# A four-layer graph network on one core: where VectorE weighs and scores in the second layer's edge loop

## The chip, the cores and the metric

The kernel runs on one core of a Trainium2 chip. The metric is the device time of one execution in microseconds (us); lower is better. The engines are TensorE (PE), VectorE (DVE), ScalarE (ACT), GpSimd (POOL) and SyncE (SP), which here only issues DMAs. Each engine runs its own instructions in the order in which they are written, and engines wait for one another on semaphores.

## The reference

3125 nodes of 128 features and 100000 edges sorted by their target pass through four graph layers, each with a residual and a layer norm. The change is in the second one, an attention layer with 4 relations and 4 heads of 32 features. Cut to its edges:

```python
for r in range(R):                                  # R = 4 relations
    mask = (edge_type == r)[:, None]
    h = (x @ W[r]).reshape(N, H, D)                 # H = 4 heads, D = 32
    e = leaky_relu(e_src + e_dst, 0.2)              # scores of an edge, from h[src], h[dst]
    e_max = maximum(segment_max(where(mask, e, -1e30), dst), 0.0)
    e_exp = where(mask, exp(e - e_max[dst]), 0.0)
    e_sum = segment_sum(e_exp, dst)
    alpha = e_exp / (e_sum[dst] + 1e-08)
    out += segment_sum(alpha[:, :, None] * h[src], dst).reshape(N, H * D)
```

## The kernel before

Each of the 128 partitions (lanes) holds 784 consecutive edges. They are worked through in 56 **halves** of 14 edges a lane; four halves make one turn of a loop (`RING` = 4, `LOOPS` = 14), and half n means the n-th of the 56, counted from 0. In a running state of 4 x 128 sums, 16 sums of exponentials and 16 maxima a lane, each edge adds its weighted features; the state after every edge is stored to DRAM (`rows1`), 14 states of 544 floats a lane and half. All of it is in `layer1_edges` (layers are counted from 0 in the code). What each engine does for a half:

- **GpSimd** fetches the features of the 14 edges by 14 indirect DMAs (L1408) into one of four buffers (`feat`), as soon as the buffer's features of four halves ago have been read (`masked`, `direct`).
- **VectorE, scores** (`score`, six steps): step 0 spreads the target's scores along the lane (L1526), step 1 adds those that came with the fetched features (L1530, waits for the fetch: `landed`), step 2 is the leaky part (L1532), steps 3 to 5 are the running maxima, forth and back, and the gap to them (L1283, L1285, L1286).
- **ScalarE** takes the exponential of the gaps (`exponentials`, L1461).
- **VectorE, weights** (`weigh`, two steps): one reduces the exponentials over relations (L1544), the other multiplies the features by them in place (L1548).
- **ScalarE** sets the weighted features of eleven edges apart by relation (`set_apart`, 44 instructions, L1470) and counts `masked`; VectorE does the last three edges itself (`weigh_apart`, L1553) and counts `direct`.
- **VectorE, sums** (`add_up`): three instructions carry the old state over (L1568, L1571, L1572), and 14 chained sums (L1579) write the 14 states into one of two buffers `rows`. The first eight read their addend from SBUF (`arena`), the last six from PSUM.
- **ScalarE** puts the sums of exponentials and the maxima into the same buffer (`fill`, L1433 and L1434), and **SyncE** stores it (L1387).

Everything is written out by hand. In `add_up` of half n, VectorE puts steps of other halves between the 14 sums: in the kernel before, the six score steps of half n + 2 behind the first six sums, and its two weight steps behind the last two.

In ScalarE's `turn` for half n, behind the eleven edges set apart, stand these lines; the score that is held for is step 0 of half n + 2, whose last column `turn_scores` copies on for the next half:

```python
if k + AHEAD1 < RING or not last:
    spread_keeps(*half(i, k + AHEAD1))
    hold(eng, scored, SCORES1 * nth(i, k + AHEAD1 - 1) + 2)
    turn_scores(*half(i, k + AHEAD1), ed[(k + AHEAD1 - 1) % 2][:, :, HALF])
stage_keeps(*half(i, k + 1))
eng.wait_ge(rows_free, nth(i, k) + 1)
fill((k - 1) % RING)
```

So the columns of half n - 1 are filled behind that hold. SyncE holds for the sums and for `filled`, issues the store, holds until it is stored and counts `rows_free`; `add_up` begins with a wait for that count, by which the store of half n - 1 must have ended before half n + 1 may begin:

```python
eng.wait_ge(rows_free, nth(i, k) + 2)
```

Of the kernel before, what the change touches and what calls it, by code (L numbers as in the profile page):

```python
# [18 lines left out]
HALF = 14  # L19
# [6 lines left out]
RING = 4  # L26
LOOPS = T // (RING * HALF)
# [64 lines left out]
def hold(eng, sem, value):  # L92

    eng.wait_ge(sem, value)
    eng.nop(nofuse=True)
# [1192 lines left out]

SCORES1 = 3 + 3
AHEAD1 = 3  # L1290
OLD1 = 3
SUMS1 = OLD1 + HALF
DIRECT = 3
# [3 lines left out]
WEIGHED1 = 2  # L1297


def layer1_edges(nc, m, I):  # L1300
# [5 lines left out]
    with phase(nc, "layer1_edges") as sem:  # L1306
# [30 lines left out]
        exped, hot_made, masked, filled = sem("exponentials"), sem("relations_staged"), sem("features_apart"), sem("state_columns_filled")  # L1337
# [10 lines left out]
        def half(i, k):  # L1348

            return (i + k // RING, k % RING)  # L1350
# [21 lines left out]
        with nc.Block() as block:  # L1372
# [39 lines left out]
            def _(eng):  # L1412
# [27 lines left out]
                eng.wait_ge(begun, 10)  # L1440
                for k in range(AHEAD1):
                    spread_keeps(0, k)
# [29 lines left out]
                def turn(i, last):  # L1472
                    for k in range(RING):
# [7 lines left out]
                        hold(eng, summed, sums_before(i, k))  # L1481
# [5 lines that stand above are left out]
# [12 lines left out]
            @block.vector  # L1499
            def _(eng):  # L1500
                f = Steps(eng, begun)
                for keeps_of in all_keeps:
                    f.put(eng.memset(keeps_of, 0.0))
                for h in range(2):
                    f.put(eng.memset(resets[h], -BIG))
                    f.put(eng.memset(sums[h], 0.0))
                f.put(eng.memset(e[:, :, 0:1], -BIG))
                f.put(eng.memset(top[RING - 1], -BIG))
                eng.wait_ge(begun, 10)
                eng.engine_nop().then_inc(carried, 1)  # L1510
                eng.engine_nop().then_inc(rows_free, 3)
                eng.engine_nop().then_inc(scored, 1)
                eng.engine_nop().then_inc(weighed, RING * WEIGHED1)
                eng.engine_nop().then_inc(summed, SUMS1)

                f.then(eng.memset(rows[1][:, HALF - 1, :], 0.0))

                def score(i, k, step):

                    now = e[:, :, 1:COLS]  # L1520
                    eng.wait_ge(scored, SCORES1 * nth(i, k) + step + 1)
                    if step == 0:
                        eng.wait_ge(ed_turned, 2 * nth(i, k) + 2)
                        eng.wait_ge(all_kept, nth(i, k) + 1)
                        ed_cols = ed[k % 2].rearrange("p a t -> p (a t)")
                        ins = eng.tensor_tensor_scan(ed_cols, all_keeps[k], ed_cols, 0.0, ALU.mult, ALU.add)  # L1526
                    elif step == 1:
                        eng.wait_ge(landed[k], 16 * HALF * (i + 1))
                        eng.wait_ge(marks, nth(i, k) + 1)
                        ins = eng.tensor_tensor(now, feat[k][:, :, D:HS].rearrange("p t a -> p a t"), ed[k % 2][:, :, 1:COLS], ALU.add)  # L1530
                    elif step == 2:
                        ins = eng.scalar_tensor_tensor(out=now, in0=now, scalar=0.2, in1=now, op0=ALU.mult, op1=ALU.max)  # L1532
                    else:
                        if step == 3:
                            eng.wait_ge(carried, nth(i, k) + 1)
                        ins = maxima_step(eng, step - 2, resets[k % 2], e, fwd, top[k], gap[k % 2])
                    ins.then_inc(scored, 1)

                def weigh(i, k, step):


                    if step == 0:
                        eng.wait_ge(exped, nth(i, k) + 1)
                        eng.tensor_reduce(weight[k % 2], ex[k % 2][:, :, 1:APART + 1].rearrange("p (r a) t -> p t a r", a=H1), AX.X, ALU.add).then_inc(weighed, 1)  # L1544
                    else:
                        eng.wait_ge(weighed, weighed_before(i, k) + 1)
                        by_head = feat[k][:, 0:APART, 0:D].rearrange("p t (a d) -> p t a d", d=D1)
                        eng.tensor_tensor(by_head, by_head, spread(weight[k % 2], 3, [P, APART, H1, D1]), ALU.mult).then_inc(weighed, 1)  # L1548

                def weigh_apart(i, k):  # L1550

                    for t in range(APART, HALF):
                        ins = eng.tensor_tensor(apart[t].rearrange("p (r a d) -> p r a d", a=H1, d=D1),  # L1553
                                                spread(feat[k][:, t, 0:D].rearrange("p (a d) -> p a d", d=D1), 1, [P, REL, H1, D1]),
                                                spread(ex[k % 2][:, :, t + 1].rearrange("p (r a) -> p r a", a=H1), 3, [P, REL, H1, D1]), ALU.mult)
                        ins.then_inc(direct, 1)

                def add_up(i, k, scores=True):


                    v = LoopSteps(eng, summed, sums_before(i, k))
                    h = k % 2
                    row, before = rows[h], rows[1 - h][:, HALF - 1, :]

                    eng.wait_ge(rows_free, nth(i, k) + 2)
                    eng.wait_ge(kept, nth(i, k) + 1)
                    eng.wait_ge(all_kept, nth(i, k) + 1)
                    v.put(eng.tensor_tensor(old.rearrange("p (a d) -> p a d", d=D1), before[:, 0:SUM].rearrange("p (a d) -> p a d", d=D1),  # L1568
                                            ex[h][:, :, 0:1].broadcast_to([P, RH, D1]), ALU.mult))
                    v.wait()  # L1570
                    v.then(eng.tensor_tensor(ex[h][:, :, 0], ex[h][:, :, 0], sums[1 - h][:, :, HALF], ALU.mult))  # L1571
                    v.put(eng.tensor_tensor_scan(sums[h].rearrange("p a t -> p (a t)"), all_keeps[k], ex[h].rearrange("p a t -> p (a t)"), 0.0, ALU.mult, ALU.add))  # L1572
                    for j in range(HALF):
                        if j < APART:
                            eng.wait_ge(masked, masked_before(i, k) + REL * (j + 1))
                        elif j == APART:
                            eng.wait_ge(direct, DIRECT * (RING + nth(i, k) + 1))
                        v.wait()
                        v.put(eng.scalar_tensor_tensor(out=row[:, j, 0:SUM], in0=row[:, j - 1, 0:SUM] if j else old, scalar=keeps[h][:, j:j + 1],  # L1579
                                                       in1=apart[j], op0=ALU.mult, op1=ALU.add))  # L1580
                        if scores and j < SCORES1:
                            score(*half(i, k + 2), j)
                        if j == 1:
                            weigh_apart(i, k)
                        if scores and j >= HALF - 2:
                            weigh(*half(i, k + 2), j - (HALF - 2))
                    v.wait()
                    assert v.n == SUMS1

                for k in range(2):  # L1590
                    for step in range(SCORES1):
                        score(0, k, step)
                for k in range(2):
                    for step in range(WEIGHED1):
                        weigh(0, k, step)
                for k in range(RING):
                    add_up(0, k)
                with eng.Fori(1, LOOPS - 1) as i:
                    for k in range(RING):
                        add_up(i, k)  # L1600
                for k in range(RING):
                    add_up(LOOPS - 1, k, scores=k + 2 < RING)

                eng.wait_ge(filled, 2 * nth(LOOPS, 0) + 2)
                f.then(eng.tensor_copy(m.lane_end[:, 0:R1], rows[1][:, HALF - 1, :]))
# [348 lines left out]
def layer2_edges(nc, m, I):  # L1954

    with phase(nc, "layer2_edges") as sem:
# [23 lines left out]
        exped, filled = sem("exponentials"), sem("state_columns_filled")  # L1980
# [6 lines left out]
        def nth(i, k):  # L1987

            return i * RING + k

        def half(i, k):

            return (i + k // RING, k % RING)
# [5 lines left out]
        with nc.Block() as block:  # L1999
# [82 lines left out]
            def _(eng):  # L2082
# [33 lines left out]
                        ins = maxima_step(eng, step - 3, resets[k % 2], e, fwd, top[k % 2], gap[k % 2])  # L2116
                    ins.then_inc(scores_made if step == SCORES2 - 1 else scored, 1)

                def add_up(i, k, scores=True):


                    eng.sem_clear(summed)
# [796 lines left out]
```

## Time and profile before

| | |
|---|---|
| median of 3 runs | 4678.1 us (4669.92 to 4688.58) |
| the profiled execution | 4688.35 us, its span 4686.6 us |
| busy over the span | PE 43%, DVE 80%, ACT 59%, POOL 70% |
| second layer's edges, first to last instruction of DVE | 1427.1 to 2514.0 us, 23% of the span |
| in 200 us of that (1900 to 2100) | DVE 190.60, ACT 172.69, POOL 153.69 us busy |

The profiled execution is 10 us, 0.2%, over the median. Times inside the profile count from the start of its span. An instruction's row gives its start and its own duration; instructions of an engine that do not depend on one another overlap by some hundredths of a microsecond, so that starts, not durations, add up. A gather of GpSimd shows 0.30 us of idle before it even when nothing holds it.

### The profile page before, as it was taken

How to read it: one execution, taken by the hardware profiler on the slowest of the kernel's cores; microseconds unless marked ns; L12 is line 12 of the kernel's file. 1: busy time of each engine (PE TensorE's matmuls, PEld its weight loads, DVE VectorE, ACT ScalarE, POOL GpSimd, SP SyncE). 2: the span in 40 equal slices, each digit the busy share in tenths (PEclk: the TensorE clock that was granted, in tenths of full speed). 3: DMA queues.
4: the chain of work that ended last, by engine and by line, in shares of the span. 5: the costliest groups of instructions: out<-in, count | busy, mean ns of one | idle time of the engine just before them, and what ended most of it. 6: DMA issues, size and time to landing. Idle time of an engine off the chain costs nothing. (4 is left out here: it accounts for less than half of the span.)

```text
span 4686.6 us, 58887 instructions
## 1 busy us (share of the span) xinstructions
PE 2037.9 (43%) x11058; PEld 1149.3 (25%) x11198; DVE 3739.5 (80%) x6910; ACT 2755.8 (59%) x6194; POOL 3259.3 (70%) x2987
## 2 busy tenths in 40 slices
PE   1878999999960000000001300000000359999995
PEld 1444444444430000000000200000000225555553
DVE  5666667666564999999997688888888669999996
ACT  0868887777735888888883323323322245666663
POOL 5678887777717777777772577777777337777774
PEclk7999999999985555555555755555555679999998
DMA  9965555555643777777774466666666323343432
GB/s 323 350 165 96 100 102 103 99 103 99 125 112 115 277 280 263 277 279 265 277 277 182 138 204 219 211 215 213 212 220 213 103 59 120 125 127 120 129 121 87
DMA packets 305268, 832.36 MB, mean 178 GB/s; under 512 B 64550, under 2 KB 197174, under 8 KB 295811
## 3 DMA queue, kind: packets, MB, share of 16 engines
q1 hardware_dynamic: 123708, 565.99, 32.4%
q0 software_dynamic: 172208, 260.10, 25.3%
q10 hardware_dynamic: 9238, 5.24, 0.4%
q14 instruction: 101, 0.82, 0.0%
q8 instruction: 13, 0.21, 0.0%
HBM read 378.43 MB, written 452.66 MB: 177 GB/s over the span
## 5 line engine op out<-in xcount | busy, mean ns | idle before, releaser
L692 POOL DMA_INDIRECT tab<-arena x560 | 888.2, 1586 | 251.1 <-issue 126.3
L1659 PE MATMUL psum<-ident,arena 128*128 128x128 f32 x15 | 3.7, 428 | 2138.1 <-DVEq L1687 2138.1
L833 PE MATMUL psum<-arena 128*128 128x512 bf16 (+1 forms) x4592 | 930.4, 353 | 6.2
L2032 POOL DMA_INDIRECT arena<-table,arena x784 | 748.6, 955 | 242.5 <-issue 238.5
L2535 POOL DMA_INDIRECT arena<-table,arena x622 | 592.2, 952 | 201.9 <-issue 183.7
L1408 POOL DMA_INDIRECT arena<-table,arena x588 | 598.2, 1017 | 179.2 <-issue 165.5
L2617 PE MATMUL psum<-arena 128*128 (+2 forms) x4023 | 670.2, 326 | 77.9 <-DVE arena L2659 43.8
L833 PEld LDWEIGHTS psum<-arena 128*128 128x128 bf16 x4704 | 430.1, 98 | 463.7 <-issue 7.4
L1659 PEld LDWEIGHTS psum<-ident,arena 128*128 128x128 f32 x15 | 2.7, 213 | 2138.6 <-DVEq L1687 2138.4
L2617 PEld LDWEIGHTS psum<-arena 128*128 (+1 forms) x4050 | 393.6, 97 | 351.2 <-issue 93.3
L1470 ACT ACTIVATE arena<-arena 128x128 f32<-128x128 f32 x1344 | 402.9, 387 | 59.9 <-issue 39.7
L2665 DVE TENSOR_SCALAR arena<-arena 128x768 bf16<-128x768 f16 x675 | 359.3, 601 | 29.9 <-DMA arena<-src_lanes 19.6
L893 ACT ACTIVATE arena<-arena 128x128 f32<-128x128 f32 x560 | 201.9, 394 | 182.8 <-DVE arena L763 182.6
L2142 DVE SCALAR_TENSOR_TENSOR arena<-arena 128x136 f32<-128x136 f32 x784 | 278.4, 355 | 37.9 <-ACT arena L2075 18.8
L763 DVE SCALAR_TENSOR_TENSOR arena<-arena 128x128 f32<-128x128 f32 x784 | 275.3, 351 | 25.3 <-DVE arena L797 5.5
L1579 DVE SCALAR_TENSOR_TENSOR arena<-arena 128x512 f32<-128x512 f32 x392 | 289.2, 738 | 3.7
L1579 DVE SCALAR_TENSOR_TENSOR arena<-arena,psum 128x512 f32<-128x512 f32 x336 | 250.6, 746 | 12.2
L752 DVE TENSOR_SCALAR arena<-arena 128x3125 bf16<-128x3125 f16 x140 | 257.5, 1840 | 0.0
L882 ACT ACTIVATE arena<-arena,ones 128x3125 bf16<-128x3125 bf16 x84 | 243.8, 2903 | 2.7
L880 ACT ACTIVATE arena<-arena 128x3125 bf16<-128x3125 f16 x84 | 242.9, 2891 | 0.0
L1408 POOL DMA_INDIRECT xT<-table,arena x196 | 199.2, 1016 | 59.7 <-issue 55.8
L2109 DVE TENSOR_TENSOR_SCAN psum<-arena,psum 128x1920 f32<-128x1920 f32 x56 | 233.0, 4161 | 5.7 <-ACT psum L2049 5.7
(424 smaller groups left out, 5015.0 us busy)
## 6 DMA issues: line engine op xcount, KB each, us to landing
rows<-arena SPq DMA_DIRECT2D x56, 3808.0 KB
arena<-seg_rows SPq DMA_DIRECT2D x112, 896.0 KB, 7.2
rows<-arena SPq DMA_DIRECT2D x56, 1008.0 KB, 4.7
rows<-arena SPq DMA_DIRECT2D x56, 896.0 KB
seg_rows<-arena SPq DMA_DIRECT2D x40, 896.0 KB
arena<-table,arena POOLq DMA_INDIRECT x1994, 3.0
arena<-src_lanes SPq DMA_DIRECT2D x56, 448.0 KB
seg_rows<-arena SPq DMA_DIRECT2D x8, 1792.0 KB, 9.8
```

The costliest lines, as they stand in the source:

```text
L692: eng.indirect_dma_start(out=m.tabs[j], out_offset=bass.IndirectOffsetOnAxis(ap=idx[g][:, k:k + 1], axis=0), in_=rows[g][:, k, 0:D], in_of ...
L752: eng.tensor_scalar(id_rows(hot[n % HOTS]), m.node_ids, of[:, CENTRED, s:s + 1], None, ALU.is_equal).then_inc(hot_made, 1)
L763: eng.scalar_tensor_tensor(out=xr[h][:, j, :], in0=prev, scalar=keeps[:, s:s + 1], in1=xr[h][:, j, :], op0=ALU.mult, op1=ALU.add).then_inc ...
L833: t = eng.matmul(ps[:, c, 0:w], part[n // 2 % PAIRS][:, n % 2, :], hot[n % HOTS][:, lo:lo + w], start=False, stop=False, skip_group_check= ...
L1408: eng.indirect_dma_start(out=feat[k][:, j, :], out_offset=None, in_=m.table1, in_offset=bass.IndirectOffsetOnAxis(ap=idx[k][:, j:j + 1], a ...
L1470: eng.activation(apart[t][:, r * D:(r + 1) * D], feat[k][:, t, 0:D], ACT.Copy, scale=hot[k % 2][:, t, r:r + 1]).then_inc(masked, 1)
L1579: v.put(eng.scalar_tensor_tensor(out=row[:, j, 0:SUM], in0=row[:, j - 1, 0:SUM] if j else old, scalar=keeps[h][:, j:j + 1], in1=apart[j], ...
L2032: eng.indirect_dma_start(out=kv[k][:, j, :], out_offset=None, in_=m.table2, in_offset=bass.IndirectOffsetOnAxis(ap=idx[k][:, j:j + 1], axi ...
L2142: v.put(eng.scalar_tensor_tensor(out=row[:, j, 0:MAX], in0=row[:, j - 1, 0:MAX] if j else old, scalar=keeps[h][:, j:j + 1], in1=row[:, j, ...
L2535: eng.indirect_dma_start(out=feat[h][:, j, :], out_offset=None, in_=m.table3, in_offset=bass.IndirectOffsetOnAxis(ap=idx[h][:, j:j + 1], a ...
L2617: t = eng.matmul(found[:, c:c + w], part[:, bass.ds(g * (TOGETHER * D) + n * D, D)], hot_cols[:, bass.ds(g * (TOGETHER * BATCH) + n * BATC ...
L2665: eng.tensor_scalar(hot[b].rearrange("p (a k) -> p a k", a=KEY_ROWS), keys, block_ids[:, b:b + 1], None, ALU.is_equal).then_inc(hot_made, 1)
```

## The change

In `add_up` of half n, the two weight steps now work on half n + 1 instead of n + 2, and stand behind the fourth and fifth sum instead of the last two; the six score steps of half n + 2 stand behind the eighth to thirteenth sum instead of the first to sixth. The weights of half 1, once made ahead of the loop, come with the others. Before the scan of sums of exponentials (L1572) stands a wait that the columns of half n - 2 are filled, as the scan writes where these are read. No instruction of ScalarE, GpSimd or SyncE is changed or moved. (An argument `weighs` that a like function of the third layer gets is not used.)

```diff
+WEIGH_AT, SCORE_AT = 3, 7
+assert SCORE_AT + SCORES1 <= HALF
...
-                def add_up(i, k, scores=True):
+                def add_up(i, k, scores=True, weighs=True, first=False):
...
                     v.then(eng.tensor_tensor(ex[h][:, :, 0], ex[h][:, :, 0], sums[1 - h][:, :, HALF], ALU.mult))
+                    if not first:
+                        eng.wait_ge(filled, 2 * nth(i, k))
                     v.put(eng.tensor_tensor_scan(sums[h].rearrange("p a t -> p (a t)"), all_keeps[k], ex[h].rearrange("p a t -> p (a t)"), 0.0, ALU.mult, ALU.add))
...
-                        if scores and j < SCORES1:
-                            score(*half(i, k + 2), j)
                         if j == 1:
                             weigh_apart(i, k)
-                        if scores and j >= HALF - 2:
-                            weigh(*half(i, k + 2), j - (HALF - 2))
+                        if weighs and WEIGH_AT <= j < WEIGH_AT + WEIGHED1:
+                            weigh(*half(i, k + 1), j - WEIGH_AT)
+                        if scores and SCORE_AT <= j < SCORE_AT + SCORES1:
+                            score(*half(i, k + 2), j - SCORE_AT)
...
-                for k in range(2):
-                    for step in range(WEIGHED1):
-                        weigh(0, k, step)
+                for step in range(WEIGHED1):
+                    weigh(0, 0, step)
                 for k in range(RING):
-                    add_up(0, k)
+                    add_up(0, k, first=k == 0)
...
-                    add_up(LOOPS - 1, k, scores=k + 2 < RING)
+                    add_up(LOOPS - 1, k, scores=k + 2 < RING, weighs=k + 1 < RING)
```

VectorE's instructions of half 0, from its beginning to step 0 of the scores, before:

```order
L1568 TENSOR_TENSOR lane_end<-arena,psum 128x512
L1571 TENSOR_TENSOR psum<-psum,arena 128x16
L1572 SCALAR_TENSOR_TENSOR arena<-arena,psum 128x240
L1579 SCALAR_TENSOR_TENSOR arena<-lane_end,arena 128x512
L1526 SCALAR_TENSOR_TENSOR arena<-arena 128x240
```

and with the change, where the lines of the sums, weights and scores are 2 to 4 higher (L1570 for L1568, L1583 for L1579, L1528 for L1526):

```order
L1570 TENSOR_TENSOR lane_end<-arena,psum 128x512
L1573 TENSOR_TENSOR psum<-psum,arena 128x16
L1576 SCALAR_TENSOR_TENSOR arena<-arena,psum 128x240
L1583 SCALAR_TENSOR_TENSOR arena<-lane_end,arena 128x512
L1583 SCALAR_TENSOR_TENSOR arena<-arena 128x512
L1555 TENSOR_TENSOR psum<-arena,psum 128x512 x3
L1583 SCALAR_TENSOR_TENSOR arena<-arena 128x512 x2
L1546 TENSOR_REDUCE psum<-psum 128x44
L1583 SCALAR_TENSOR_TENSOR arena<-arena 128x512
L1550 TENSOR_TENSOR arena<-arena,psum 128x11x128
L1583 SCALAR_TENSOR_TENSOR arena<-arena 128x512 x3
L1528 SCALAR_TENSOR_TENSOR arena<-arena 128x240
```

Step 0 of the scores has moved from behind one sum to behind eight sums, the three edges set apart and both weight steps.

On ScalarE the same place of the program, the end of `turn`, reads with the change as before but for line numbers 2 higher: keeps spread (L1422), the hold, the scores turned (L1430, L1431), keeps staged (L1425), the columns filled (L1435, L1436), and then the next half's edges set apart:

```order
L1422 ACTIVATE arena<-keep 128x16x14
L94 ISA x2
L1430 ACTIVATE arena<-arena 128x16x14
L1431 ACTIVATE arena<-arena 128x16
L1425 REGISTER_ALU
L1425 ACTIVATE arena<-keep 128x14
L1435 ACTIVATE arena<-arena 128x14x16
L1436 ACTIVATE arena<-arena 128x14x16
```

Nothing has moved here: the hold still stands ahead of the filling.

## Rows read from the trace of the kernel before

**Rows 1.** Busy times over 200 us of the edge loop: window, length, PE, PEld, DVE, ACT, POOL, clock, DMA.

```profile
1900.00:2100.00 200.00, 0.00 (x0) 0.00 (x0) 190.60 (x302) 172.69 (x593) 153.69 (x152) 0.50 0.74 271
```

**Rows 2.** Waits from 1480 to 2480 us: who, for whom, total, times, longest.

```profile
ACT arena L1428 <- DVE arena L1526: 85.9, 42, 2.6
...
DVE xT L1530 <- issue: 15.0, 27, 1.3
DVE xT L1530 <- DMA arena<-table,arena: 10.9, 20, 0.6
...
DVE lane_end L1568 <- issue: 1.9, 5, 0.6
```

**Rows 3.** GpSimd's gathers in time: start, duration, the idle before.

```profile
1930.77 0.94 POOL L1408 DMA_INDIRECT xT<-table,arena  x1 [0.30 <-issue]
1932.02 1.46 POOL L1408 DMA_INDIRECT xT<-table,arena  x1 [0.30 <-ACT arena L1470]
...
1945.64 0.94 POOL L1408 DMA_INDIRECT xT<-table,arena  x1 [0.30 <-issue]
```

**Rows 4.** VectorE in time, one half and the next one's beginning.

```profile
1925.47 0.68 DVE L1568 TENSOR_TENSOR lane_end<-arena,psum 128x512 f32<-128x512 f32 x1
...
1927.09 0.75 DVE L1579 SCALAR_TENSOR_TENSOR arena<-lane_end,arena 128x512 f32<-128x512 f32 x1
1927.76 0.65 DVE L1526 TENSOR_TENSOR_SCAN arena<-arena 128x240 f32<-128x240 f32 x1
...
1930.13 1.88 DVE L1553 TENSOR_TENSOR psum<-arena,psum 128x512 f32<-128x512 f32 x3
1931.92 0.74 DVE L1579 SCALAR_TENSOR_TENSOR arena<-arena 128x512 f32<-128x512 f32 x1
...
1937.86 3.88 DVE L1579 SCALAR_TENSOR_TENSOR arena<-arena,psum 128x512 f32<-128x512 f32 x5
1941.65 0.34 DVE L1544 TENSOR_REDUCE psum<-psum 128x44 f32<-128x176 f32 x1
1941.90 0.74 DVE L1579 SCALAR_TENSOR_TENSOR arena<-arena,psum 128x512 f32<-128x512 f32 x1
1942.56 1.61 DVE L1548 TENSOR_TENSOR arena<-arena,psum 128x1408 f32<-128x1408 f32 x1
1944.09 0.68 DVE L1568 TENSOR_TENSOR lane_end<-arena,psum 128x512 f32<-128x512 f32 x1
```

**Rows 5.** ScalarE in the same half.

```profile
1928.63 0.58 ACT L1428 ACTIVATE arena<-arena 128x224 f32<-128x224 f32 x1 [0.62 <-DVE arena L1526]
...
1929.81 0.57 ACT L1434 ACTIVATE arena<-arena 128x224 f32<-128x224 f32 x1
1930.28 6.03 ACT L1470 ACTIVATE arena<-arena 128x128 f32<-128x128 f32 x20
...
1937.33 0.37 ACT L1417 ACTIVATE arena<-reset 128x224 f32 x1
```

**Rows 6.** DMA issues of SyncE: a store of states, the next load.

```profile
1930.61 0.35 SPq L1387 DMA_DIRECT2D rows<-arena  x1
1943.33 0.34 SPq L1377 DMA_DIRECT2D arena<-seg_dst  x1
```

**Rows 7.** SyncE's waits for a store, all 56 (1480 to 2530 us).

```profile
SPq L95 <- DMA rows<-arena: 658.8, 56, 12.8
```

**Rows 8.** The same for the last four, when no gather runs (2464 to 2530 us).

```profile
SPq L95 <- DMA rows<-arena: 41.2, 4, 10.7
```

**Rows 9.** VectorE: the last weight step before the loop for half 0, beginnings of halves 2 and 53.

```profile
1468.86 1.62 DVE L1548 TENSOR_TENSOR arena<-arena,psum 128x1408 f32<-128x1408 f32 x1
...
1517.43 0.68 DVE L1568 TENSOR_TENSOR lane_end<-arena,psum 128x512 f32<-128x512 f32 x1
...
2464.02 0.68 DVE L1568 TENSOR_TENSOR lane_end<-arena,psum 128x512 f32<-128x512 f32 x1
...
2507.49 4.86 DVE L1579 SCALAR_TENSOR_TENSOR arena<-arena,psum 128x512 f32<-128x512 f32 x6
```

More of the change, by code:

```diff
@@ L2117, in score, with add_up @@
                     ins.then_inc(scores_made if step == SCORES2 - 1 else scored, 1)
-                def add_up(i, k, scores=True):
+                def add_up(i, k, scores=True, weighs=True):
                     eng.sem_clear(summed)
```

## The prediction

> **What bounds the kernel now.** I read the waits of the edge loop first, then one half of each engine in time, then the stores. Busy shares settle nothing here: VectorE is busy 190.6 of 200 us, ScalarE 172.7, GpSimd 153.7 [rows 1], so all three are close. A half takes (2464.02 - 1517.43) / 51 = 18.56 us [rows 9].
>
> The waits show two things. VectorE waits for fetched features at score step 1, 25.9 us in all [rows 2], about half a microsecond a half, while GpSimd waits for no engine: the 0.30 us ahead of each gather is there whoever is named as its releaser, so the two named releasers had long been done [rows 3]. GpSimd therefore runs freely, and its 14 gathers set the half. Undisturbed they would take 14 x (0.94 + 0.30) = 17.4 us; some take longer, 1.46 us for one of them [rows 3]. VectorE alone would need 18.56 - 0.5 = 18.1 us. That is the wait the change can touch.
>
> The second thing is a chain that is hidden today, and almost in the way. ScalarE waits 85.9 us, 42 times, at L1428 for step 0 of the scores [rows 2]; it is held there before it fills the columns of the half before; SyncE stores only when they are filled; and VectorE may begin the next half only when that store has ended. In one half of the trace: VectorE begins at 1925.47, step 0 ends at 1927.76 + 0.65 = 1928.41 [rows 4], the columns are full at 1929.81 + 0.57 = 1930.38 [rows 5], the store is issued at 1930.61, and the next load, which stands right behind the end of the store, at 1943.33 [rows 6]. VectorE begins the next half at 1944.09 [rows 4]. Less than a microsecond is left, and five times there was a short wait at L1568 (1.9 us in all) [rows 2].
>
> **The change, step by step.**
>
> *Step 0 of the scores comes later.* Before, it ends 1928.41 - 1925.47 = 2.94 us after the half begins. After, these stand ahead of it, each step from start to start in [rows 4]: to the first sum 1927.09 - 1925.47 = 1.62; a sum whose result the next instruction needs, (3.88 - 0.74) / 4 = 0.785; a sum followed by something else 1927.76 - 1927.09 = 0.67; the three edges set apart 1931.92 - 1930.13 = 1.79; the first weight step 1941.90 - 1941.65 = 0.25; a sum to the second weight step 1942.56 - 1941.90 = 0.66; the second weight step 1944.09 - 1942.56 = 1.53. In the new order: 1.62 + 0.785 + 0.67 + 1.79 + 0.785 + 0.67 + 0.25 + 0.66 + 1.53 + 2 x 0.785 + 0.67, and step 0 itself 0.65: it ends 11.65 us after the beginning, 8.7 us later than now.
>
> *What is late then.* The hold on ScalarE is not moved. Behind it are queued the turned scores, the keeps, the columns of the half before and everything of the next half, and behind the columns SyncE's store. The chain of one half becomes: 11.65 to the end of step 0; 1930.38 - 1928.41 = 1.97 until the columns are full [rows 4, 5]; 1930.61 - 1930.38 = 0.23 to the issue [rows 5, 6]; the store, S; and 0.15 to VectorE, an estimate, near the 0.22 between step 0's end and L1428 [rows 4, 5]. That is 14.0 + S, and it closes on itself, as the next half begins only then.
>
> *S.* SyncE waits 658.8 us for 56 stores, of which 41.2 for the last four, when no gather runs [rows 7, 8]. So a store beside gathers takes (658.8 - 41.2) / 52 = 11.88 us, one without 41.2 / 4 = 10.30 us, each plus the 0.35 us of the issue [rows 6]: 12.2 and 10.65 us. The longest wait, 12.8 us, makes 13.15. After the change GpSimd may fetch for a half only when the three edges of four halves ago are set apart, some 5 us into a half (1.62 + 0.785 + 0.67 + 1.88 = 4.96), and fetches for some 18 us, to 23; the store runs from 13.9 to 26. So about 9 of its 12 us still lie beside gathers, and I take 12.0, nearer to the first. A half then takes 14.0 + 12.0 = 26.0 us; bounds 24.65 and 27.15.
>
> *Is ScalarE ready when step 0 ends?* Yes. The next half's first five edges follow the full columns at once (6.03 us), the exponentials end 1937.33 + 0.37 - 1930.38 = 7.3 us after them [rows 5], and 24 more instructions at 6.03 / 20 take 7.2 us: 14.5 us in all, of a half of 26. The weight steps need those exponentials, made 7.3 us after the columns are full, while VectorE reaches them S + 0.4 + 6.3 = 18.7 us after: no wait, though they now belong to a half one nearer. It would take ScalarE more than 11 us of delay to open one here. The new wait for columns filled costs nothing, as the store that VectorE waited for came behind the same filling.
>
> *The sum.* The first beginning that a late store holds is half 2's, and every one to half 53 follows at 26.0 us instead of 18.56: 51 x 7.44 = +379 us. At the start, one half's weights less stand ahead of the loop: half 0 begins when L1548 ends, about 1470.4, and half 1 some 19 us later, at 1489.5. Step 0 there ends at 1501.2, and with 1.97 + 0.23 + 12.2 + 0.15 half 2 begins at 1515.7, instead of 1517.43 [rows 9]: -2. At the end, the last three fills no longer wait for a score, but the store of half 53 still holds half 55; I put that at +5, an estimate from the same terms. Altogether +382 us on 4688.35, 5070; the three runs lie around 4678.1, 10 us lower, so 5060 as a median. The bounds of S make it 51 x (24.65 - 18.56) = +311, or 51 x 8.59 = +438: with the same +3 and from 4678.1, 4992 and 5119.
>
> *The moved instructions themselves.* None is added, none shortened. Four pairs of sums follow one another directly after, six before, each worth 0.785 - 0.67 = 0.115 us; under a half of 26 us nothing of it is seen. Fetched features, now needed at the ninth sum, are there much earlier, so the 25.9 us of [rows 2] go.
>
> **What lengthens the gathers, and a rule.** The gather of 1.46 us began at 1932.02, 0.10 us into a sum that reads two SBUF operands (1931.92 for 0.74) [rows 3, 4]; at 1945.64, in the stretch where VectorE's operands lie partly in PSUM, a gather took 0.94. If that is cause and effect, taking the scores from between the SBUF sums could let all 14 run in 17.4 us, and VectorE's 18.1 us would be the half. By the Trainium skill, SBUF — State Buffer, section "Who interferes with whom", a VectorE instruction with two SBUF inputs contends with a GpSimd instruction that reads SBUF, and the later one is blocked until the first ends; the row of 1.46 us agrees. By that rule alone this change would gain; it is the third case below.
>
> **The ways it could go.**
>
> *The store holds each half* (forecast): for it, every link is a row, and the slack today is under 1 us. 5060 us, 4992 to 5119. Chance 0.94.
>
> *The scores move and nothing else does*: no measurable change. Only the ends differ: the last fetch meets VectorE later in its half, with 8.7 us more sums already done, so 4678 - 9 = 4669. It needs the hold not to delay the store, that is, 14.0 + S under 18.56 and S under 4.6 us, less than half of the shortest seen. Chance 0.03.
>
> *The gathers run undisturbed* (the other side): GpSimd's half falls to 17.4 and VectorE's 18.1 decides, 51 x 0.46 = 23 us, with the 9 of the ends 4678 - 32 = 4646. For it speaks the 1.46 us gather; against it the same S under 4.6 us, without which GpSimd is not the bound at all. Chance 0.03.
>
> **How the numbers follow.** Faster or slower means by over 0.5%, about what a measurement of this kernel can tell from no change. The forecast is the first case, 5060. Its own bounds, 4992 to 5119, come from S; the other two cases hold 0.06 together and are left out of the range, which I set at 4990 to 5118. Slower 0.94; the second case, -0.2%, counts as no change, 0.03; the third, -0.7%, as faster, 0.03.
>
> **What would show it.** In the profile after: VectorE idle some 8 us before L1570 in nearly every half; ScalarE's wait at L1430 for the scan rising from 2 to about 10 us each; halves 26 us apart; SyncE's wait for a store still 11 to 12 us, and its wait for the filled columns grown by about 8 us; gathers held by the edges set apart, where no engine held them before; no wait of VectorE at L1532 for features. Each weight step at the fourth sum should find its exponentials done. I am wrong if the store is issued while VectorE is still in the first sums of a half, if halves stay near 18.6 us apart, or if the wait stands at the weights instead; wrong in size if a store takes well under 10 us once GpSimd pauses.

## The result, and the profile after

The change made the kernel slower: 5102.32 us (5100.27 to 5106.03, 8 runs) against 4683.34 us (4665.63 to 4692.58, 8 runs), a ratio of 1.0902 (95% interval 1.0882 to 1.0923). 5060 was forecast, in 4990 to 5118. The profiled execution has a span of 5105.1 us, 418.5 more than before.

The waits first. Those of the changed kernel's edge loop from 1480 to 2900 us, to be held against [rows 2] (L1570 stands for L1568, L1430 for L1428, L1528 for L1526, L1532 for L1530, L1555 for L1553); columns are total, times, longest:

```profile
ACT arena L1430 <- DVE arena L1528: 511.1, 52, 10.8
DVE lane_end L1570 <- issue: 335.1, 39, 8.9
POOL arena L1410 <- DVE psum L1555: 297.5, 35, 9.5
...
DVE lane_end L1570 <- SPq L95: 119.7, 13, 9.6
POOL xT L1410 <- DVE psum L1555: 97.2, 12, 8.5
...
DVE xT L1532 <- issue: 1.8, 2, 1.4
```

VectorE now waits at the beginning of 52 halves, (335.1 + 119.7) / 52 = 8.7 us each, where five short waits were. For most of them the profile names no releaser, for 13 SyncE's hold. ScalarE's wait for step 0 of the scores has grown from 2 to 9.8 us, GpSimd now waits for the edges that VectorE sets apart, and the wait for features is all but gone (1.8 us).

One half of VectorE in time, against [rows 4]:

```profile
2003.27 0.69 DVE L1570 TENSOR_TENSOR lane_end<-arena,psum 128x512 f32<-128x512 f32 x1 [9.44 <-SPq L95]
2003.99 0.18 DVE L1573 TENSOR_TENSOR psum<-psum,arena 128x16 f32<-128x16 f32 x1
2004.30 0.65 DVE L1576 TENSOR_TENSOR_SCAN arena<-arena,psum 128x240 f32<-128x240 f32 x1
...
2014.41 0.65 DVE L1528 TENSOR_TENSOR_SCAN arena<-arena 128x240 f32<-128x240 f32 x1
...
2020.41 0.73 DVE L1583 SCALAR_TENSOR_TENSOR arena<-arena,psum 128x512 f32<-128x512 f32 x1
2029.82 0.69 DVE L1570 TENSOR_TENSOR lane_end<-arena,psum 128x512 f32<-128x512 f32 x1 [8.68 <-issue]
```

ScalarE in the same half, against [rows 5]:

```profile
2015.29 0.58 ACT L1430 ACTIVATE arena<-arena 128x224 f32<-128x224 f32 x1 [8.17 <-DVE arena L1528]
...
2016.47 0.57 ACT L1436 ACTIVATE arena<-arena 128x224 f32<-128x224 f32 x1
```

and SyncE, against [rows 6]:

```profile
2017.27 0.35 SPq L1389 DMA_DIRECT2D rows<-arena  x1
2030.36 0.34 SPq L1379 DMA_DIRECT2D arena<-seg_dst  x1
```

Followed through: VectorE begins at 2003.27, step 0 ends at 2014.41 + 0.65 = 2015.06, the columns are full at 2016.47 + 0.57 = 2017.04, the store is issued at 2017.27, and VectorE begins again at 2029.82. The last sum of the half had ended at 2021.14: 8.7 us of nothing.

The beginnings of halves 2 and 53 and the last sums, against [rows 9]:

```profile
1522.85 0.69 DVE L1570 TENSOR_TENSOR lane_end<-arena,psum 128x512 f32<-128x512 f32 x1 [8.00 <-issue]
...
2879.43 0.69 DVE L1570 TENSOR_TENSOR lane_end<-arena,psum 128x512 f32<-128x512 f32 x1 [6.58 <-issue]
...
2928.19 4.87 DVE L1583 SCALAR_TENSOR_TENSOR arena<-arena,psum 128x512 f32<-128x512 f32 x6
```

A half takes (2879.43 - 1522.85) / 51 = 26.60 us, 8.04 more than before: 51 x 8.04 = 410 of the 418.5 us. From half 53's beginning to the last sum's end it is 53.6 us against 48.3, +5.3.

SyncE's waits for the 52 stores beside which gathers run, of the changed kernel (1480 to 2880 us):

```profile
SPq L95 <- DMA rows<-arena: 629.5, 52, 12.9
```

That is 12.1 us each, against 11.88 by [rows 7, 8].

### The profile page after: what moved, and what is told of

Read it like the earlier page. It is cut to its first block and busy times, and to the rows that moved or that the text cites. A ratio compares the mean times of both kernels' runs of the same rounds, so it can differ in the third digit from the quotient of the medians.

```text
span 5105.1 us, 58942 instructions
## 1 busy us (share of the span) xinstructions
PE 2042.7 (40%) x11058; PEld 1152.7 (23%) x11198; DVE 3731.3 (73%) x6910; ACT 2751.8 (54%) x6194; POOL 3241.6 (63%) x2987
## 5 line engine op out<-in xcount | busy, mean ns | idle before, releaser
L1570 DVE TENSOR_TENSOR lane_end<-arena,psum 128x512 f32<-128x512 f32 x56 | 38.5, 687 | 458.6 <-issue 335.1
L1430 ACT ACTIVATE arena<-arena 128x224 f32<-128x224 f32 x56 | 32.6, 583 | 511.4 <-DVE arena L1528 511.4
L1583 DVE SCALAR_TENSOR_TENSOR arena<-arena 128x512 f32<-128x512 f32 x392 | 294.6, 751 | 10.8 <-DVE arena L1583 0.5
L1583 DVE SCALAR_TENSOR_TENSOR arena<-arena,psum 128x512 f32<-128x512 f32 x336 | 245.6, 731 | 1.0
```

## The experiments

In what follows, the kernel before has its runs on the same chip beside it (medians of 4667.5 to 4675.6), and ratios are to those. A difference from the changed kernel is between medians of different runs, and between these the median of the kernel before moved by up to 16 us (4667.5 to 4683.3).

**Where ScalarE fills the columns.** Three kernels move the filling and leave VectorE's order alone: early in the changed kernel, early in the kernel before, and only ahead of the hold in the changed one.

```diff
                         set_apart(i, k, range(APART // 2))
+                        eng.wait_ge(summed, sums_before(i, k) - SUMS1 + OLD1)
+                        eng.wait_ge(rows_free, nth(i, k) + 1)
+                        fill((k - 1) % RING)
...
-                        eng.wait_ge(rows_free, nth(i, k) + 1)
-                        fill((k - 1) % RING)
```

> The changed kernel, VectorE's order untouched; ScalarE only fills the columns of the half before earlier in its turn, behind the first five edges set apart, with a wait for the scan of sums instead of for the whole half, so that the filling no longer stands behind the hold for step 0 of the scores. Chain theory (hold, filling, store, next half): the 8.6 us of wait at L1570 go, a half falls from 26.6 to about 18.2 us, bounded by GpSimd's gathers or VectorE itself; some 4655 us, below the kernel before by about 28. Rival (the store itself is late, by its size or beside the gathers): about 5100, a wait of 8 us stays. Rival (VectorE's own new waits, at the weights or for filled columns, cost the time): about 5100.

Measured: 4658.92 us (4656.7 to 4663.48), ratio 0.9964 (0.9948 to 0.9979). VectorE's waits in it, 1480 to 2450 us:

```profile
DVE lane_end L1571 <- DVE arena L1584: 8.1, 13, 0.7
DVE xT L1533 <- issue: 6.6, 3, 4.6
...
DVE psum L1547 <- ACT psum L1463: 0.9, 1, 0.9
```

With VectorE's new order untouched, the 455 us of wait are 8, in 13 pieces of at most 0.7 us. So neither that order by itself nor the store by itself costs the 419 us; it is the filling held back behind step 0. This version is also the one that beats both kernels, if only by 0.4%.

> The kernel before with the same earlier filling. Chain theory: the store was hidden there with just under a microsecond to spare, and GpSimd's gathers set the half, so the time stays within 0.5% of 4683 us; the short waits at L1568 (1.9 us in all) go. Rival (the late filling already cost the kernel before something through the store running beside the wrong gathers): 10 us or more faster.

Measured: 4694.35 us (4691.03 to 4698.26), ratio 1.0043 (1.0027 to 1.0058). The time is inside the expected 0.5%, but on the side of a loss, and the profile has another wait in it, 1480 to 2480 us:

```profile
DVE psum L1545 <- ACT psum L1461: 29.9, 12, 2.7
DVE xT L1531 <- issue: 7.9, 1, 7.9
```

The short waits at the beginnings are gone as expected. In the old order the weights stand behind the thirteenth sum, soon after the scores of the same half, and the filling (about 1 us) now stands on ScalarE ahead of the exponentials in between. But it stands there in every half, and the 12 waits come once a turn of the loop, each behind an idle stretch of ScalarE where its own turn begins again:

```profile
1925.94 5.95 ACT L1470 ACTIVATE arena<-arena 128x128 f32<-128x128 f32 x20 [6.62 <-DVE arena L1580]
...
1933.45 0.35 DVE L1545 TENSOR_REDUCE psum<-psum 128x44 f32<-128x176 f32 x1 [2.47 <-ACT psum L1461]
```

The profile names a sum as its releaser, but what ScalarE does next, at 1925.68, is a register instruction of its own loop (L1494), whose branch stood at 1918.64. This idle is 6.6 us in each turn here and 1.1 to 1.4 in the two profiles of the kernel before. The half with it takes some 20.5 us, the other three 17.9, less than the means of the kernel before. So within the loop the loss lies at ScalarE's turn; what lengthens the idle there no run shows, and whether the early filling by itself costs the old order anything stays open.

The third kernel moves the filling only this far:

```diff
                         hold(eng, summed, sums_before(i, k))
+                        eng.wait_ge(rows_free, nth(i, k) + 1)
+                        fill((k - 1) % RING)
                         if k + AHEAD1 < RING or not last:
                             spread_keeps(*half(i, k + AHEAD1))
...
-                        eng.wait_ge(rows_free, nth(i, k) + 1)
-                        fill((k - 1) % RING)
```

> The changed kernel, with the filling only moved ahead of the keeps and of the hold for step 0, still behind all eleven edges set apart. Chain theory: the store then waits for ScalarE's setting apart instead of for the score, a good 6 us earlier in the half: about 20.1 us a half, 2.5 us of wait left at L1570, some 4780 us. Rival (the hold is not what delays the store): about 5100.

Measured: 4846.91 us (4838.66 to 4847.49), ratio 1.0381 (1.0365 to 1.0397). That takes back 255 of 419 us, 67 fewer than expected. The filling now stands behind the 44 instructions that set edges apart, and these behind the hold for the score of the half before; halves do not settle at one length, as three beginnings show:

```profile
2101.46 0.69 DVE L1570 TENSOR_TENSOR lane_end<-arena,psum 128x512 f32<-128x512 f32 x1 [9.14 <-issue]
...
2119.41 0.69 DVE L1570 TENSOR_TENSOR lane_end<-arena,psum 128x512 f32<-128x512 f32 x1
...
2141.87 0.69 DVE L1570 TENSOR_TENSOR lane_end<-arena,psum 128x512 f32<-128x512 f32 x1 [4.68 <-issue]
```

17.95 and 22.46 us here. The same four lengths, about 18.5, 27.7, 17.9 and 22.5 us, come back in every turn of the loop, 21.65 on the mean for the 20.1 expected. In the longest, ScalarE's turn begins again, with an idle stretch for which the profile names no releaser:

```profile
2160.58 5.95 ACT L1472 ACTIVATE arena<-arena 128x128 f32<-128x128 f32 x20 [6.06 <-issue]
```

Without it a turn would have four halves of (86.6 - 6.1) / 4 = 20.1 us, an estimate from these numbers. The sum with one length for all halves left this idle out; where it comes from no run shows.

**Where the scores stand.** The weights stay where the change put them; only the number moves:

```diff
-WEIGH_AT, SCORE_AT = 3, 7
+WEIGH_AT, SCORE_AT = 3, 0
```

> The changed kernel with the score steps back behind the first six sums, the weights left where the change put them. Chain theory: step 0 ends 8.7 us earlier, and the store no longer holds VectorE for 8.6 us; but ScalarE can set no edge apart before the weights at the fifth sum, and comes to the filling a little later than before, which leaves some 1.7 us of wait: a half of about 19.7 us, some 4745 us. Rival (the weights one half ahead cause the loss): most of the 419 us stay, about 5000 or more.

Measured: 4742.21 us (4740.32 to 4742.83), ratio 1.0142 (1.0111 to 1.0174), as expected. The wait that is left, and where ScalarE's delay is from (1480 to 2500 us):

```profile
ACT arena L1472 <- DVE arena L1550: 143.8, 38, 4.7
DVE lane_end L1570 <- SPq L95: 61.8, 46, 2.5
```

ScalarE waits for the weight step L1550 before it can set edges apart, so comes later to the filling, and VectorE pays 61.8 / 46 = 1.3 us a time. The weights' part of the change costs 1.4% in this form; the place of the scores makes the rest.

```diff
-WEIGH_AT, SCORE_AT = 3, 7
+WEIGH_AT, SCORE_AT = 3, 4
```

> The changed kernel with the scores from the fifth sum on instead of the eighth. Chain theory: step 0 ends three sums earlier, 2 x 0.785 + 0.67 = 2.24 us, and each half is shorter by just that: 24.35 us instead of 26.6, 51 x 2.24 = 114 us less, some 4988 us. Rivals in which the place of step 0 is not what counts (store size, the wait for filled columns, the weights): about 5100.

Measured: 4982.58 us (4981.84 to 4987.31), ratio 1.0658 (1.0625 to 1.0692), 120 us less than the changed kernel where 114 were expected. VectorE's wait, 1480 to 2780 us:

```profile
DVE lane_end L1570 <- SPq L95: 328.6, 52, 7.0
```

328.6 instead of 454.8 us in 52 halves: 2.43 us each for 2.24 us that step 0 ends earlier. The loss goes by the place of step 0.

**The store's length.** A second, smaller store behind the first:

```diff
+                        hold(eng, stored, 32 * RING * i + 32 * k + 16)
+                        eng.dma_start(lanes(m.rows1)[:, bass.ds(i * (RING * HALF) + k * HALF, 4), :], rows[k % 2][:, 0:4, :]).then_inc(stored, 16)
-                        hold(eng, stored, 16 * RING * i + 16 * k + 16)
+                        hold(eng, stored, 32 * RING * i + 32 * k + 32)
```

> The changed kernel with a second store of 4 of the 14 states behind the first, before the buffer counts as free: some 3 us of packets and 1.5 us of issue and landing more. Chain theory: all of it lands in the half, 26.6 + 4.5 = 31.1 us, some 5335 us. Rival (the store is not what VectorE waits for): no change from 5102.

Measured: 5322.27 us (5321.84 to 5322.71), ratio 1.1399 (1.1378 to 1.1419): 220 us more than the changed kernel, about 4.2 us in each of some 52 halves, for an estimated 4.5. What the store gains in length, the half gains.

Then the gathers beside it; `apart_from` counts ended stores, from 5:

```diff
                         for j in range(HALF):
+                            if j == 6:
+                                hold(eng, apart_from, nth(i, k) + 1)
```

> The changed kernel; GpSimd holds the last 8 of a half's 14 gathers until the store that is then under way has ended, so that only some 3 gathers run beside a store instead of 8 or 9. Theory (a store is longer by about 0.2 us for each gather beside it, from 10.65 us with none to 12.5 with 8 or 9): the store falls to about 11.3 us, the half from 26.6 to about 25.4, some 60 us less, 5040. Rival (the store's length does not hang on the gathers): about 5100; slower if the held gathers come too late for the scores.

Measured: 5083.61 us (5082.43 to 5087.49), ratio 1.085 (1.0807 to 1.0894): 19 us less than the changed kernel (24 by the ratios), a third of what was expected. SyncE's waits for the store (1480 to 2860 us):

```profile
SPq L95 <- DMA rows<-arena: 607.3, 52, 12.5
```

11.7 us each instead of 12.1. The store does get shorter with fewer gathers beside it, but the held gathers ran on into the next store. Of these starts, the first three are of gathers beside the store issued at 2031.33, the last is of one held until that store had ended:

```profile
2030.20 0.95 POOL L1414 DMA_INDIRECT arena<-table,arena  x1 [0.30 <-issue]
2031.45 0.94 POOL L1414 DMA_INDIRECT arena<-table,arena  x1 [0.30 <-issue]
...
2035.20 0.95 POOL L1414 DMA_INDIRECT arena<-table,arena  x1 [0.30 <-issue]
2043.87 0.95 POOL L1414 DMA_INDIRECT arena<-table,arena  x1 [7.72 <-SPq L1392]
```

Five instead of eight or nine (the one under way at the issue counted) made 0.4 us; the step from there to the 10.3 us of wait with none [rows 8] no run takes apart.

**What lengthens the gathers.** The kernel before, profiled once more:

> The kernel before once more, unchanged, for its profile: its times lie in two groups, about 4667 and about 4690 us, and the first profile was of the second (4688). Theory (a gather waits for a VectorE instruction with two SBUF operands that is under way, and the two engines settle in one of two alignments): in a run of the first group the gathers of the second layer are shorter on average than 1.017 us, about 0.98, and a half takes about 18.1 us instead of 18.56. Rival (the groups come from another phase): halves of 18.56 us and gathers of 1.017 us in either group.

Measured: 4668.25 us in one execution, 20 us under the first profiled one. VectorE's waits in it (1480 to 2460 us):

```profile
DVE lane_end L1568 <- issue: 6.8, 8, 1.4
DVE lane_end L1568 <- SPq L95: 1.6, 4, 0.6
DVE xT L1530 <- issue: 1.2, 1, 1.2
```

and its gathers (busy time, mean ns):

```profile
L1408 POOL DMA_INDIRECT arena<-table,arena x549 | 540.1, 984 | 167.3 <-issue 164.9 <-ACT psum L1470 0.9 <-DVE psum L1553 0.9
```

against these of the first execution (1480 to 2460 us):

```profile
L1408 POOL DMA_INDIRECT arena<-table,arena x548 | 559.7, 1021 | 167.0 <-issue 153.3 <-ACT arena L1470 7.6 <-DVE psum L1553 6.1
```

Same kernel, gathers 37 ns shorter on the mean, and VectorE's wait for features (L1530) that the prediction began with is 1.4 us in all instead of 25.9. Half 0 began at 1480.8 and half 55 at 2480.3 there, (2480.3 - 1480.8) / 55 = 18.17 us, against (2497.4 - 1479.1) / 55 = 18.51 in the first: 55 x 0.34 = 19 of the 20 us lie in these halves.

To test the cause, the changed kernel got eight extra sums in its idle time:

```diff
+                    if scores:
+                        extra = LoopSteps(eng, extras, 8 * nth(i, k))
+                        for _ in range(8):
+                            extra.put(eng.tensor_tensor(old, row[:, 0, 0:SUM], apart[HALF - 1] if k % 2 else row[:, 1, 0:SUM], ALU.add))
+                            extra.wait()
```

> The changed kernel with eight extra VectorE sums of 512 in its idle time at the end of each half, written where nothing reads them; in even halves both operands lie in SBUF, in odd halves one lies in PSUM. Theory (a gather waits for a VectorE instruction with two SBUF operands that is under way): gathers that start beside the extra sums take up to 0.7 us longer in even halves and 0.94 us in odd ones. Rival (gathers are lengthened by whatever VectorE runs, or by the DMA traffic): the same durations in both. The time stays near 5102 under either, as the store still sets the half.

Measured: 5136.4 us (5135.74 to 5137.06), ratio 1.096 (1.0903 to 1.1017). The extra sums of an even and an odd half:

```profile
2033.59 5.78 DVE L1597 TENSOR_TENSOR lane_end<-arena 128x512 f32<-128x512 f32 x8
...
2060.08 5.74 DVE L1597 TENSOR_TENSOR lane_end<-arena,psum 128x512 f32<-128x512 f32 x8
```

and the gathers beside them:

```profile
2034.78 1.05 POOL L1411 DMA_INDIRECT arena<-table,arena  x1 [0.30 <-issue]
2036.13 1.15 POOL L1411 DMA_INDIRECT arena<-table,arena  x1 [0.30 <-issue]
2037.58 1.15 POOL L1411 DMA_INDIRECT arena<-table,arena  x1 [0.30 <-issue]
2039.04 1.15 POOL L1411 DMA_INDIRECT arena<-table,arena  x1 [0.30 <-issue]
...
2061.26 0.95 POOL L1411 DMA_INDIRECT arena<-table,arena  x1 [0.30 <-issue]
2062.52 0.94 POOL L1411 DMA_INDIRECT arena<-table,arena  x1 [0.30 <-issue]
2063.76 0.95 POOL L1411 DMA_INDIRECT arena<-table,arena  x1 [0.30 <-issue]
```

1.05 to 1.15 us beside two SBUF operands, 0.95 beside one of each, with a store running in both (issued at 2029.68 and at 2056.14). The whole trace agrees: of 121 gathers that had an extra sum with two SBUF operands beside them 0.2 us after they began, 103 took 1.02 to 1.45 us and 18 the usual 0.94 to 0.95; of 129 with the other kind, none took over 0.96. So a gather is lengthened by the place of VectorE's operands, not by VectorE's being busy. By the Trainium skill, SBUF — State Buffer, section "Who interferes with whom", two SBUF inputs contend with a GpSimd instruction that reads SBUF; this pair of rows agrees. The time rose by 34 us, against the expectation. The profile has 11 waits at L1571 of 59.4 us in all for which it names no releaser, one in each turn of the loop; in one of them SyncE's next load, which stands right behind the end of the store, was issued 2.4 us before VectorE began:

```profile
2013.25 0.34 SPq L1380 DMA_DIRECT2D arena<-seg_dst  x1
...
2015.67 0.69 DVE L1571 TENSOR_TENSOR lane_end<-arena,psum 128x512 f32<-128x512 f32 x1 [5.57 <-issue]
```

VectorE's branch back to the start of its loop (L1607) stands at 2010.22 there, behind the extra sums, and its next instruction at 2015.41; in the changed kernel these two are 0.3 us apart. So VectorE came 1.6 to 2.8 us after the store's end at 11 of these turns, some 22 us in all more than in the changed kernel: this turn, and not the store, made most of the 34 us. What takes VectorE those 5 us at the turn no run shows.

Last, an order for VectorE on top of the early filling, the three edges set apart one each behind the first three sums:

```diff
-                        if j == 1:
-                            weigh_apart(i, k)
+                        if j < DIRECT:
+                            weigh_apart(i, k, [APART + j])
```

> The kernel with the early filling, and the three edges that VectorE sets apart itself put one each behind the first three sums instead of all behind the second. If VectorE itself now sets the half (18.06 us, with next to no waits), two direct pairs of sums less are worth 2 x 0.115 us a half, 12 us in all: some 4647 us. If the gathers set it, no change from 4659.

Measured: 4670.28 us (4666.89 to 4673.38), ratio 1.0001 (0.9991 to 1.0011): 11 us slower than the early filling alone, where 12 us of gain or none were expected. VectorE's wait for features is back (1480 to 2480 us):

```profile
DVE xT L1533 <- issue: 31.0, 16, 4.8
```

and the gathers are longer, as in the kernel with the early filling and here (1480 to 2460 us):

```profile
L1410 POOL DMA_INDIRECT arena<-table,arena x551 | 534.5, 970 | 167.9 <-issue 165.2 <-ACT psum L1472 2.4 <-ACT arena L1472 0.3
```

```profile
L1410 POOL DMA_INDIRECT arena<-table,arena x553 | 545.8, 987 | 168.5 <-issue 161.5 <-ACT psum L1472 6.7 <-ACT arena L1472 0.3
```

VectorE did gain what was expected, but only in three halves of four: 17.6 us for 17.9. The waits come once a turn of the loop, 1.8 to 1.9 us each, and that half takes 20.1 us for 18.4. GpSimd gathers without a pause in both kernels, so its longer gathers (17 ns each, 14 a half) set the pace, and VectorE's gain became a wait for them.

## Why the prediction was right, and where its size missed

*What bounds the kernel.* Half right. The hidden chain was there and had next to no slack. That the gathers set the half held for the profiled execution, but not plainly for the second one: there GpSimd did not pause either, at 14 x (0.984 + 0.30) = 18.0 us a half, but VectorE hardly waited for features, and a half took 18.17. The two engines are so close that these profiles do not tell which of them set it.

*Step 0 later.* Forecast 11.65 us after the beginning, measured 2015.06 - 2003.27 = 11.79. Of the 0.14 more, 0.09 lie at L1576, which carries the new wait for filled columns and starts 0.31 us behind L1573, where L1572 had started 0.22 behind L1571 (1926.40 and 1926.18 in the trace of before); that wait was put at nothing.

*What is late then.* Right in each link: 1.98 us to full columns (1.97), 0.23 to the issue (0.23). That this chain is the cause is shown by the early filling (4659 us with VectorE's order as changed) and by the fifth-sum order (2.43 us a half back for 2.24).

*S is the term that was mis-sized.* With 0.15 to VectorE, 12.15 us were forecast from issue to the next half; it was 2029.82 - 2017.27 = 12.55. I had let the store shrink because gathers run beside only 9 of its 12 us. But gathers that start together behind the edges set apart run at 1.25 us, where they were longer before, and many of them still met the store: in the changed kernel the starts from 2017.36 to 2026.10 are eight. Time beside them was the wrong measure. Their number is not the right one either, as most stores of the kernel before met nine and were shorter. What goes with the length is the DMA packets of gathers that were moved while a store was under way, counted over the first 50 stores of a trace: 161 a store before, 169 in the changed kernel and 147 with the gathers held, and the store's last packet ended 11.61, 11.85 and 11.40 us after the issue. But a longer store also meets more packets, and no run separates the two, so the cause of the longer S stays open.

0.40 and 0.14 make the half 26.54 in this place, 26.60 on the mean, against 26.0: 51 x 0.60 = 31 of the 42 us between 5060 and 5102. Of the rest, some 6 us lie ahead of the loop's first score step that waits for features, which came at 1453.90 in this profile (L1532) and at 1447.90 in that of before (L1530), and the median of before stood 5 us higher in these runs.

*ScalarE ready; no wait at the weights; the end.* Right: no wait at L1546 in the loop, 9.8 us of ScalarE's wait for 10 forecast, +5.3 us at the end for +5. Half 2 began at 1522.85, that is 1516.9 without the 6 us, for 1515.7.

*The rivals.* That nothing else would move, and that the gathers would run undisturbed, both needed a store under 4.6 us; it took 12.5. With the chain out of the way, the early filling gave 4659 for the 4646 of the third case. Its gathers were shorter, 0.981 us on the mean of all 784 for 1.017 in the first profile of the kernel before. But with the same filling in the old order they took 0.977, so it is not shown that moving the scores away from the SBUF sums is what shortened them.

*The row on the undisturbed gather.* The gather of 1945.64 that took 0.94 was a poor witness: a sum with two SBUF operands began beside it at 1945.71 (L1579). What counts is whether such an instruction is already under way when the gather begins. In the trace of before, between 1485 and 2450 us, 277 gathers began beside one, and 160 of them took over 1.0 us; of the 452 others none took over 0.96.

## What to carry to other kernels

When an instruction is moved later on its engine, look for another engine that holds for it, and at everything queued behind that hold, not only at what uses its result: here a hold for a copy of 16 columns kept back a store. Slack on such a chain is read from starts in one period (here under 1 us), as hardly any wait shows it. And a hold costs least when work that does not need it stands in front of it.

## What the runs showed of the hardware that was not expected

A GpSimd indirect gather that took 0.94 us by itself took up to 1.46 us when it began while a VectorE instruction with two SBUF operands was under way, though by no means always, and 0.94 to 0.96 us beside a sum with one operand in PSUM. That one kernel settles in different alignments of the two engines by this, and so in different times, fits the two profiles of the kernel before (4688 and 4668 us, gathers of 1.02 and 0.98 us) but was not tested. A 3.9 MB store from SBUF took 10.7 us alone and 12.2 to 12.5 us beside eight or nine gathers, the issue included. And where ScalarE's or VectorE's loop begins again, the engine stood idle for a time that differed between versions of the same loop: ScalarE for 1.1 to 1.4 us in the kernel before and the changed one, 6.6 us in the former with the early filling.
